# A gated cross-attention block: fewer GpSimd operations beside VectorE's, the second half's parts amid the gate parts, and the first query tile written once

## The chip, the cores and the metric

One Trainium2 chip; the program runs on 8 cores at once, each on a share of the batch, with no traffic between cores. Each core has five engines with instruction queues of their own: TensorE (PE in the profile; PEld are its weight loads), VectorE (DVE), ScalarE (ACT), GpSimd (POOL) and SyncE (SP, which here only issues DMAs). They meet only through semaphores. The metric is the device time of the slowest core in microseconds. The kernel before takes 95.0 us, the median of three runs (94.98, 95.00 and 95.43).

## The reference

A block of two residual steps on x (32 sequences of 128 tokens, 128 features), everything f32:

```python
# attention: 16 heads of width 8; query from LN(x), keys and values from ctx
q, k, v = heads(LN(x) @ Wq.T + bq), heads(ctx @ Wk.T + bk), heads(ctx @ Wv.T + bv)
scores  = where(mask == 0, -1e9, q k^T / sqrt(8))
x = x + tanh(g_xattn) * (softmax(scores) v @ Wo.T + bo)

# feed-forward: 8 slices of 16 features a token, each a token of its own
h      = LN(x) @ Wm + bm                       # t = h as rows of 16
w      = softmax(t @ expert_emb)               # 16 experts, the best 2 kept
eo     = gelu(t @ W1[e] + b1[e]) @ W2[e] + b2[e]
comb   = sum over the 2 kept experts of w * eo
x = x + tanh(g_ffn) * (comb @ Wo + bo)
```

LN is a layer norm without scale or shift. Each core has 4 sequences, that is 512 tokens.

## The kernel before

The 4 sequences are two halves `g` of two sequences (256 tokens in the free dimension, 128 features in the partitions). The code is one list of calls for each engine, written out by hand; each call is a helper that waits on semaphores and then issues one to eight instructions. There is no scheduler, so an instruction that waits holds up everything behind it in its engine's list.

The attention stage. ScalarE reads the projections out of PSUM and adds the bias: `k_bf` (bf16), `k_full` (f32), `q_full` (f32). The largest score of each query is found first, with bf16 products: `peak_mask(b, i)` and `peak_product(b, i)` on TensorE put the masked scores of sequence `b` and head quad `i` into one of two PSUM banks, and VectorE's `peak(b, i)` takes the maximum (L462). The product's left side is `q_quads`, four slots in each of which only 32 of the 128 rows are not zero; ScalarE writes one such slot of 32 rows with each call in `quads` (L830). Its right side is `k_diag`, the keys multiplied by a 0/1 column for each of the four heads in a quad (`keys_apart`, L480, VectorE). After the four maxima of a sequence, `max_turn` transposes them, VectorE's `shift(b)` spreads them (L467), and `scores(b)` with `q_diag` (f32, the queries multiplied by the same columns: `queries_apart`, spread over VectorE L487, ScalarE L840 and GpSimd L300), `score_masks` and `shifted` give the shifted scores. ScalarE's `exps` (L809) makes the probabilities, `values_sum` and `weights_sum` (L1041) sum with them.

`peak_mask` alternates between the two banks, so mask k waits for maximum k-2; the five maxima of one sequence and the next follow one another through both engines. `max_turn(b)` and `shift(b)` come after the last of them.

GpSimd has, at the same time: the bias of the values written into `v_blk` (`values`, L311), the bias row `tbo` (L316), and the split of the first expert weights into bf16 parts: `w1_left` (L320) and `w1_stk` (L324), each over 1024 elements, each waiting for a product by ScalarE (`w1_off`, L863 and L871). `pickb`, a memset of `h_stk` and the residual biases follow.

The feed-forward stage. `h_split` on ScalarE makes the bf16 high part of h and the full h; two further bf16 parts follow (`h_parts`, for the second half on GpSimd, L356 to L360). SyncE stores each part to a scratch tensor in memory as it comes (L254) and, once the three stores of a half have landed, loads all of them back spread over the partitions as `h_stk` (L261). `first_product(n)` (L1157) is the first expert product, n = 0 to 31, 16 for each half; from n = 16 it needs the second half's `h_stk`. ScalarE applies GELU to each (L907), `second_product` (L1174) follows two or three later. The gates of a half (softmax and best two) are worked out on VectorE and GpSimd; their three bf16 parts (`share_parts`, L399 to L405) are transposed on TensorE at n = 12 and n = 23 (`gates_turn`, L1102), copied by VectorE (L627), repeated over the rows (`repeat_gates`, L1121) and multiplied onto the expert outputs (L638).

## Time and profile before

| what | value |
| --- | --- |
| median of the runs | 95.0 us |
| the profiled execution's own time | 95.33 us |
| its span, slowest core (core 0) | 93.8 us |
| spans of the eight cores | 92.5 to 93.8 us |
| PE busy | 80.3 us (86%) |
| DVE busy | 65.3 us (70%) |
| ACT busy | 59.9 us (64%) |
| POOL busy | 41.6 us (44%) |
| chain that ended last, by engine | PE 59%, DMA 10%, DVE 10%, issue 10%, POOL 7% |
| granted TensorE clock, mean of core 0 | 0.998 |

The span is the time from a core's first to its last instruction; 1.53 us of the profiled execution's time lie outside it. All rows are of core 0. A row of a timeline merges neighbouring instructions of one line (x2, x3). TensorE's two halves of the end are seen in the busy shares: from about 10 us on it seldom has a gap of a microsecond, and where it has one, that gap is on the chain that ends last.

### The profile page before, as it was taken

Reading aid. Unit: us, or ns where it says so; the run is one execution under the profiler, and the core shown is the slowest. Engines: PE = TensorE matmul, PEld = TensorE weight load, DVE = VectorE, ACT = ScalarE, POOL = GpSimd, SP = SyncE. Lnnn points to the kernel's source line nnn. Section 1 sums busy time; section 2 is a strip of 40 time slices with the busy share of each in tenths; the row PEclk is TensorE's granted clock in tenths of the full one; section 3 lists DMA queues with packets and bytes.
Section 4 is the critical chain, followed back from the end, with each engine's and each line's share of the span. In section 5 each row is a group of like instructions: output and inputs, shape, how many; then the busy total and the mean of one; then the engine's idle time right before and its main releaser. Section 6 shows DMA issues by size and latency. Waiting matters only on the chain.

```text
span 93.8 us, 2304 instructions; the slowest of 8 cores (92.5 to 93.8 us)
## 1 busy us (share of the span) xinstructions
PE 80.3 (86%) x701; PEld 35.0 (37%) x710; DVE 65.3 (70%) x139; ACT 59.9 (64%) x84; POOL 41.6 (44%) x56
## 2 busy tenths in 40 slices
PE   3966969859899999988969899997599999898980
PEld 1325425213647345546532233331333432242470
DVE  1057897998476799267888747999773865488840
ACT  3243998692340080187889999999499979967110
POOL 6940470796880008100002148860847995251400
PEclk9999999999999999999999999999999999999999
DMA  1979992000000000013400002116000000000003
GB/s 5 247 156 240 356 313 92 0 3 7 0 0 17 0 0 0 7 52 115 119 7 7 3 3 84 51 33 168 7 0 0 0 0 0 3 0 7 0 11 101
DMA packets 4801, 5.20 MB, mean 55 GB/s; under 512 B 326, under 2 KB 4022, under 8 KB 4662
## 3 DMA queue, kind: packets, MB, share of 16 engines
q1 hardware_dynamic: 4646, 4.85, 18.8%
q10 hardware_dynamic: 144, 0.21, 0.8%
q8 instruction: 6, 0.10, 0.4%
q14 instruction: 5, 0.04, 0.1%
HBM read 3.98 MB, written 1.05 MB: 54 GB/s over the span
## 4 chain that ended last, share of the span: by engine, by line
PE 59%; DMA 10%; DVE 10%; issue 10%; POOL 7%; DVEq 1%; ACT 0%; POOLq 0%; SPq 0%; ACTq 0%
PE psum L1174 9%; PE psum L1041 9%; PE psum L960 8%; PE psum L1157 8%; DMA h_stk<-h_scr 5%; PE psum L1022 5%; DMA x_sb<-x 4%; PE psum L1121 3%; PE psum L981 3%; PE psum L1190 2%; POOL rs L289 2%; DMA h_scr<-h_part 2%; DVE xn L452 2%; PE psum L1032 1%; PE psum L935 1%
## 5 line engine op out<-in xcount | busy, mean ns | idle before, releaser
L907 ACT ACTIVATE hid<-psum 128x1024 f32<-128x1024 f32 x32 | 31.2, 1024 | 4.2 <-PE psum L1157 4.2
L1157 PE MATMUL psum<-h_stk,w_stk 128*128 128x512 bf16 x59 | 17.3, 381 | 2.3 <-DMA h_stk<-h_scr 1.6
L1174 PE MATMUL psum<-hid,sb_e 128*32 128x512 f32 x128 | 17.0, 604 | 0.0
L289 POOL TENSOR_TENSOR rs<-ve,minus_half 128x2 f32<-128x2 f32 x4 | 3.2, 798 | 25.1 <-DVE ve L447 25.1
L809 ACT ACTIVATE prob<-psum 128x1024 f32<-128x1024 f32 x8 | 7.8, 1023 | 10.2 <-PE psum L1032 10.2
L462 DVE TENSOR_REDUCE m_sb<-psum 128x4 f32<-128x512 f32 x16 | 10.6, 684 | 2.6 <-remote 1.5
L386 POOL TENSOR_TENSOR w_rep<-w_rep 128x512 f32<-128x512 f32 x7 | 8.8, 1278 | 5.9 <-DVE w_rep L638 3.3
L1157 PEld LDWEIGHTS psum<-h_stk,w_stk 128*128 128x128 bf16 x64 | 4.7, 97 | 15.6 <-issue 15.0
L960 PE MATMUL psum<-mask_qb,identb 128*128 128x512 bf16 x16 | 5.9, 381 | 1.2 <-DVE m_sb L462 1.2
L638 DVE TENSOR_TENSOR w_rep<-psum,prob 128x512 f32<-128x512 f32 x8 | 5.3, 681 | 2.4 <-PE psum L1121 2.0
L1121 PE MATMUL psum<-gT,repb 128*128 128x256 bf16 x32 | 5.4, 272 | 0.3 <-DVE w_rep L644 0.3
L505 DVE RECIPROCAL rden<-psum 128x128 f32<-128x128 f32 x4 | 3.8, 958 | 2.6 <-PE psum L1041 2.6
L960 PE MATMUL psum<-mask_kb,identb 128*128 128x512 bf16 x16 | 4.7, 378 | 0.4 <-issue 0.2
L981 PE MATMUL psum<-k_diag,q_quads 128*128 128x512 bf16 x13 | 4.9, 378 | 0.2 <-issue 0.2
L923 PE MATMUL psum<-warm 128*128 128x512 bf16 x8 | 3.4, 609 | 1.6 <-DVE warm L665 1.6
L1022 PE MATMUL psum<-q_diag,k_full 32*128 32x512 f32 x32 | 4.6, 640 | 0.0
L1041 PE MATMUL psum<-prob,sb_d 128*32 128x128 f32 x128 | 4.3, 276 | 0.3 <-issue 0.3
L638 DVE TENSOR_TENSOR w_rep<-psum,v_blk 128x512 f32<-128x512 f32 x4 | 2.7, 690 | 2.7 <-PE psum L1121 2.7
L1174 PEld LDWEIGHTS psum<-hid,sb_e 128*32 128x32 f32 x128 | 2.6, 108 | 5.0 <-issue 4.8
L830 ACT ACTIVATE q_quads<-psum,sb_a 32x256 bf16<-32x256 f32 x8 | 3.7, 466 | 1.0 <-PE psum L947 0.9
L1121 PEld LDWEIGHTS psum<-gT,repb 128*128 128x128 bf16 x32 | 3.0, 97 | 3.5 <-issue 0.9
L1041 PE MATMUL psum<-prob,v_blk 128*32 128x128 f32 x128 | 4.3, 276 | 0.0
(145 smaller groups left out, 143.4 us busy)
## 6 DMA issues: line engine op xcount, KB each, us to landing
sb_e<-pack_e SPq DMA_DIRECT2D x1, 1032.0 KB, 11.2
w_raw<-w SPq DMA_DIRECT2D x1, 512.0 KB, 8.9
sb_d<-pack_d SPq DMA_DIRECT2D x1, 384.0 KB, 7.8
h_scr<-h_part SPq DMA_DIRECT2D x2, 192.0 KB, 2.1
h_stk<-h_scr SPq DMA_DIRECT2D x1, 384.0 KB, 4.3
h_stk<-h_scr SPq DMA_DIRECT2D x1, 288.0 KB, 3.5
mask_qi<-mask_q SPq DMA_DIRECT2D x1, 256.0 KB, 5.7
sb_c<-pack_c SPq DMA_DIRECT2D x1, 256.0 KB, 6.5
```

Source lines behind the costliest of these rows:

```text
L386: nc.gpsimd.tensor_tensor(z[:, g, 0, f, :], z[:, g, 0, f, :], z[:, g, 1, f, :], ALU.add).then_inc(z_sum, 1)
L462: nc.vector.reduce_max(m_sb[:, b, i, 0:IN_QUAD], peak_bank[k % 2].rearrange("p (j n) -> p j n", n=S), AXX).then_inc(m_ready, 1)
L638: nc.vector.tensor_tensor(gate_rows(z, k).rearrange("p f n -> p (f n)"), rep_bank(k)[:, :], held(k), ALU.mult).then_inc(rep_read, 1)
L809: nc.scalar.activation(prob[:, b % PROB_BUFS, 2 * h:2 * h + 2, :].rearrange("p i n -> p (i n)"), psum[:, 2 * h:2 * h + 2, :].rearrange("p ...
L907: nc.scalar.activation(hid[:, n % HID_BUFS, :], psum[:, slot:slot + 2, :].rearrange("p k n -> p (k n)"), ACT.Gelu).then_inc(hid_sb, 1)
L960: mm(dst[:, :], identb[:, :], mask_tile[:, b, :].unsqueeze(1).broadcast_to([P, IN_QUAD, S]), start=True, stop=False, skip_group_check=True)
L981: mm(peak_bank[k % 2], q_quads[:, g, i, first:first + S], k_diag[:, b, :, :].rearrange("p j n -> p (j n)"), start=False, stop=True, skip_g ...
L1022: mm(score_bank[i], k_full[rows, g, first:first + S], q_diag[rows, b, :, :].rearrange("p j n -> p (j n)"), start=False, stop=False, skip_g ...
L1041: last = mm(dst[c * 32:(c + 1) * 32, :], factor(c, j), prob[:, b % PROB_BUFS, c, j * S:(j + 1) * S], start=(j == 0), stop=(j == IN_QUAD - 1))
L1121: last = mm(rep_bank(k)[:, odd * N:(odd + 1) * N], repb[:, first:first + P], gT[:, g, pair, :], start=True, stop=True)
L1157: last = mm(bank[2 * (n % 2) + k], w1_stk[:, tile * P:(tile + 1) * P], h_stk[:, g, pair, :].rearrange("p f n -> p (f n)"), start=True, sto ...
L1174: last = mm(y_bank[k % 2][t * 32:(t + 1) * 32, :], at["w2"][:, tile * 32:(tile + 1) * 32], hid[:, slot, t % 2 * 2 * N:(t % 2 + 1) * 2 * N] ...
```

## The change

On ScalarE the four 32-row writes of the first half's `q_quads` go; one write of all 128 rows to a new bf16 tile `q_bf` takes their place, and VectorE copies from it the four 32-row pieces (`queries_placed`) between `stats(1)` and the mask bias of the keys. The second half's `q_quads` stay as they were. GpSimd's two and VectorE's two `q_diag` products of the second half go to ScalarE, behind the second `w1_off`. On VectorE the three `q_diag` products of the first half and the first two `k_diag` products of the second now stand in one row ahead of `peak(0, 3)`, and the other two behind it. GpSimd's `values(0)` now also waits for `xn_ready` 2, that is for the second half's layer norm on VectorE; `w1_stk` moves behind the memset of `h_stk` and the residual biases; the first `rstd` of the second norm moves behind the small operations that followed it. On TensorE `values_sum(0)` moves behind `shifted(1)` and `peak_product(2, 1)`. In the feed-forward stage GpSimd's `h_parts(1)` moves between the first and the second instruction of `share_parts(0)`.

```diff
@@ GpSimd
-            def queries_apart(g, heads):
-...
             def values(g):
                 pool.wait_ge(v_raw_ready, g + 1)
                 if g == 0:
+                    pool.wait_ge(xn_ready, 2)
                     pool.wait_ge(v_zero, 1)
...
             values(1)
-            queries_apart(1, (0,))
             pool.wait_ge(w1_off_ready, 1)
             nc.gpsimd.tensor_tensor(w1_left[:, :], w1_raw[:, :], w1_off[:, :], ALU.add).then_inc(w1_left_ready, 1)
-            queries_apart(1, (2,))
-            pool.wait_ge(w1_off_ready, 2)
-            pool.wait_ge(w1_left_ready, 1)
-            nc.gpsimd.tensor_tensor(w1_stk[:, :], w1_left[:, :], w1_off[:, :], ALU.add).then_inc(w1_ready, 1)
             pool.wait_ge(e_in, 16)
             nc.gpsimd.tensor_copy(pickb[:, :], at["pick"]).then_inc(pick_ready, 1)
-            pool.wait_ge(w1_ready, 1)
+            pool.wait_ge(w1_left_ready, 1)
...
                 residual_bias(g, x2[:, g, :], x_of[g], tbo, xn_ready, xb_ready)
-            rstd(0, ve2, rs2, ln2_ve, ln2_rs)
+            pool.wait_ge(w1_off_ready, 2)
+            nc.gpsimd.tensor_tensor(w1_stk[:, :], w1_left[:, :], w1_off[:, :], ALU.add).then_inc(w1_ready, 1)
...
                 nc.gpsimd.tensor_copy(t["parts"][:, :, 0, :], t["share"][:, :, :]).then_inc(part_ready, 1)
+                if g == 0:
+                    h_parts(1)
                 pool.wait_ge(part_ready, 3 * g + 1)
...
             share_parts(0)
-            h_parts(1)
@@ VectorE
+            def queries_placed():
+                dve.wait_ge(q_high, 1)
+                dve.wait_ge(quads_zero, 1)
+                for i in range(QUADS):
+                    rows = slice(32 * i, 32 * (i + 1))
+                    nc.vector.tensor_copy(q_quads[rows, 0, i, :], q_bf[rows, :]).then_inc(quads_ready[0], 1)
...
             stats(1, x_of[1], bn1, mv1, ve1, ln1_bn, ln1_mv, ln1_ve)
+            queries_placed()
             mask_bias(mask_ki, mask_kb, mk_in, mk_ready)
             peak(0, 0)
             norm1(1)
             peak(0, 1)
             peak(0, 2)
-            queries_apart(0, (0,))
-            keys_apart(1, (0,))
-            queries_apart(0, (1,))
+            queries_apart(0, (0, 1, 2))
+            keys_apart(1, (0, 1))
             peak(0, 3)
-            queries_apart(0, (2,))
-            keys_apart(1, (2, 1))
+            keys_apart(1, (2, 3))
             shift(0)
             peak(1, 0)
             peak(1, 1)
-            keys_apart(1, (3,))
             peak(1, 2)
-            queries_apart(1, (1,))
             peak(1, 3)
             peak(2, 0)
             shift(1)
-            queries_apart(1, (3,))
@@ ScalarE
             v_copy(0)
-            quads(0, (0,))
+            with_bias(0, q_bf[:, :], q_bank[0], q_ps, C_BQ, q_high)
             queries(0)
-            quads(0, (1,))
+            keys_high(1)
             keys(1)
-            quads(0, (2,))
-            keys_high(1)
             v_copy(1)
-            quads(0, (3,))
             queries_apart(0, (3,))
...
             nc.scalar.activation(w1_off[:, :], w1_left[:, :], ACT.Copy, scale=col(C_W1B)).then_inc(w1_off_ready, 1)
+            queries_apart(1, (0, 1, 2, 3))
             exps(1, 0)
@@ TensorE
             scores(1)
-            values_sum(0)
             peak_mask(2, 1)
             shifted(1)
             peak_product(2, 1)
+            values_sum(0)
             weights_sum(0)
```

VectorE, from the second half's first norm to `shift(0)`. `xn` is the norm, `m_sb` a maximum, `shifts` what `shift` writes. Before:

```order
L452 TENSOR_SCALAR xn<-sb_c,mv1,rs1 128x128 [waits ln1_rs]
L452 TENSOR_SCALAR xn<-sb_c,mv1,rs1 128x128
L462 TENSOR_REDUCE m_sb<-psum 128x4 [waits peak_ps] x2
L487 TENSOR_SCALAR q_diag<-q_full,sb_a 128x2x128 [waits q_all]
L480 TENSOR_SCALAR k_diag<-k_bf,sb_a 128x2x128 [waits k_high]
L487 TENSOR_SCALAR q_diag<-q_full,sb_a 128x2x128 [waits q_all]
L462 TENSOR_REDUCE m_sb<-psum 128x4 [waits peak_ps]
L487 TENSOR_SCALAR q_diag<-q_full,sb_a 128x2x128 [waits q_all]
L480 TENSOR_SCALAR k_diag<-k_bf,sb_a 128x2x128 [waits k_high]
L480 TENSOR_SCALAR k_diag<-k_bf,sb_a 128x2x128
L467 TENSOR_TENSOR shifts<-psum,sb_a 128x512 [waits mT_ps]
```

The same stretch now:

```order
L443 TENSOR_SCALAR xn<-sb_c,mv1,rs1 128x128 [waits ln1_rs]
L443 TENSOR_SCALAR xn<-sb_c,mv1,rs1 128x128
L453 TENSOR_REDUCE m_sb<-psum 128x4 [waits peak_ps] x2
L478 TENSOR_SCALAR q_diag<-q_full,sb_a 128x2x128 [waits q_all]
L478 TENSOR_SCALAR q_diag<-q_full,sb_a 128x2x128 x2
L471 TENSOR_SCALAR k_diag<-k_bf,sb_a 128x2x128 [waits k_high]
L471 TENSOR_SCALAR k_diag<-k_bf,sb_a 128x2x128
L453 TENSOR_REDUCE m_sb<-psum 128x4 [waits peak_ps]
L471 TENSOR_SCALAR k_diag<-k_bf,sb_a 128x2x128 [waits k_high]
L471 TENSOR_SCALAR k_diag<-k_bf,sb_a 128x2x128
L458 TENSOR_TENSOR shifts<-psum,sb_a 128x512 [waits mT_ps]
```

Five products stand ahead of the fourth maximum instead of three, and two behind it instead of three.

GpSimd in the same stretch: `v_blk` is `values`, `w1_left` and `w1_stk` the long ones. Before:

```order
L311 TENSOR_TENSOR v_blk<-hT,sb_d 128x8x4x8 [waits v_raw_ready,v_zero,d_in]
L316 TENSOR_SCALAR tbo<-sb_d,tgx 128x128 [waits tanh_ready]
L311 TENSOR_TENSOR v_blk<-hT,sb_d 128x8x4x8 [waits v_raw_ready]
L300 TENSOR_SCALAR q_diag<-q_full,sb_a 128x2x128 [waits q_all]
L320 TENSOR_TENSOR w1_left<-w1_raw,w1_off 128x1024 [waits w1_off_ready]
L300 TENSOR_SCALAR q_diag<-q_full,sb_a 128x2x128 [waits q_all]
L324 TENSOR_TENSOR w1_stk<-w1_left,w1_off 128x1024 [waits w1_off_ready,w1_left_ready]
L326 CAST pickb<-sb_e 128x576 [waits e_in]
```

And now:

```order
L306 TENSOR_TENSOR v_blk<-hT,sb_d 128x8x4x8 [waits v_raw_ready,xn_ready,v_zero,d_in]
L311 TENSOR_SCALAR tbo<-sb_d,tgx 128x128 [waits tanh_ready]
L306 TENSOR_TENSOR v_blk<-hT,sb_d 128x8x4x8 [waits v_raw_ready]
L314 TENSOR_TENSOR w1_left<-w1_raw,w1_off 128x1024 [waits w1_off_ready]
L316 CAST pickb<-sb_e 128x576 [waits e_in]
L321 MEMSET h_stk 32x2048 [waits w1_left_ready,v_sb,tb_ready,pick_ready]
L327 TENSOR_TENSOR x2<-x0_sb,tbo 128x256 [waits h_zero,tb_ready,xn_ready]
```

`w1_left` no longer stands behind a `q_diag` product that waits for the second half's queries; only `w1_off_ready` holds it. `pickb` and the memset follow it at once.

GpSimd at the gates of the first half (`parts0`, `share_left0`) and the parts of the second half's h. Before:

```order
L399 CAST parts0<-share0 128x16x16 [waits share_ready]
L401 TENSOR_TENSOR share_left0<-share0,parts0 128x256 [waits part_ready]
L403 CAST parts0<-share_left0 128x16x16 [waits left_ready]
L405 TENSOR_TENSOR parts0<-share_left0,parts0 128x16x16 [waits part_ready]
L356 TENSOR_TENSOR h_left<-hT,h_part 128x256 [waits h_full]
L358 CAST h_part<-h_left 128x256 [waits h_rest]
L360 TENSOR_TENSOR h_part<-h_left,h_part 128x256 [waits h_mid]
```

And now:

```order
L389 CAST parts0<-share0 128x16x16 [waits share_ready]
L346 TENSOR_TENSOR h_left<-hT,h_part 128x256 [waits h_full]
L348 CAST h_part<-h_left 128x256 [waits h_rest]
L350 TENSOR_TENSOR h_part<-h_left,h_part 128x256 [waits h_mid]
L393 TENSOR_TENSOR share_left0<-share0,parts0 128x256 [waits part_ready]
L395 CAST parts0<-share_left0 128x16x16 [waits left_ready]
L397 TENSOR_TENSOR parts0<-share_left0,parts0 128x16x16 [waits part_ready]
```

Three instructions change places with three.

## Rows read from the trace of the kernel before

**Rows 1.** Chain that ended last, core 0: start us, us, what.

```profile
11.45 0.62 issue
12.07 0.43 DVE xn L452
...
17.54 0.39 PE psum L1032 x4
...
19.97 0.69 DVE m_sb L462
...
25.14 1.08 PE psum L1041 x32
```

**Rows 2.** Timeline of GpSimd, 10 to 27 us: start, us, engine line op, tiles, [idle before].

```profile
10.24 0.77 POOL L289 TENSOR_TENSOR rs<-ve,minus_half 128x2 f32<-128x2 f32 x1 [3.37 <-DVE ve L447]
11.34 0.72 POOL L311 TENSOR_TENSOR v_blk<-hT,sb_d 128x256 f32<-128x256 f32 x1 [0.33 <-DMA sb_d<-pack_d]
12.04 0.61 POOL L316 TENSOR_SCALAR tbo<-sb_d,tgx 128x128 f32<-128x128 f32 x1
...
17.84 2.12 POOL L320 TENSOR_TENSOR w_left<-w_raw,w_off 128x1024 f32<-128x1024 f32 x1
...
21.84 2.13 POOL L324 TENSOR_TENSOR w_stk<-w_left,w_off 128x1024 bf16<-128x1024 f32 x1 [0.97 <-ACT w_off L871]
...
24.89 1.80 POOL L333 MEMSET h_stk<- 32x2048 f32 x1 [0.24 <-POOL pickb L326]
```

**Rows 3.** Timeline of VectorE, 13 to 25 us.

```profile
13.61 0.34 DVE L487 TENSOR_SCALAR q_diag<-q_full,sb_a 128x256 f32<-128x256 f32 x1
13.87 0.28 DVE L480 TENSOR_SCALAR k_diag<-k_bf,sb_a 128x256 bf16<-128x256 bf16 x1
...
14.84 0.69 DVE L462 TENSOR_REDUCE m_sb<-psum 128x4 f32<-128x512 f32 x1 [0.44 <-PE psum L981]
...
16.32 0.69 DVE L467 TENSOR_TENSOR shifts<-psum,sb_a 128x512 bf16<-128x512 f32 x1
...
18.32 1.73 DVE L480 TENSOR_SCALAR k_diag<-k_bf,sb_a 128x256 bf16<-128x256 bf16 x1
...
23.13 0.99 DVE L487 TENSOR_SCALAR q_diag<-q_full,sb_a 128x256 f32<-128x256 f32 x1
```

**Rows 4.** Timeline of TensorE: one row at 20 us, the others from 60 to 68 us.

```profile
20.80 0.38 PE L960 MATMUL psum<-mask_qb,identb 128*128 128x512 bf16 x1 [1.00 <-DVE m_sb L462]
...
60.73 0.61 PE L1102 MATMUL psum<-identb,parts 128*128 128x128 bf16 x8
...
64.11 1.06 PE L1174 MATMUL psum<-hid,sb_e 128*32 128x512 f32 x8
66.75 0.38 PE L1157 MATMUL psum<-h_stk,w_stk 128*128 128x512 bf16 x1 [1.57 <-DMA h_stk<-h_scr]
```

**Rows 5.** Timeline of ScalarE, 13 to 27 us.

```profile
13.55 0.37 ACT L797 COPY xT<-psum 128x256 f32<-128x256 f32 x1
13.82 1.15 ACT L863 ACTIVATE w_off<-w_raw,sb_a 128x1024 bf16<-128x1024 f32 x1
...
18.03 1.94 ACT L809 ACTIVATE prob<-psum 128x1024 f32<-128x1024 f32 x2 [0.76 <-PE psum L1032]
...
20.49 1.15 ACT L871 ACTIVATE w_off<-w_left,sb_a 128x1024 bf16<-128x1024 f32 x1
```

**Rows 6.** Timeline of ScalarE, 61 to 68 us.

```profile
65.28 0.69 ACT L911 ACTIVATE prob<-psum,sb_a 128x512 f32<-128x512 f32 x1
67.27 1.02 ACT L907 ACTIVATE hid<-psum 128x1024 f32<-128x1024 f32 x1 [1.30 <-PE psum L1157]
```

**Rows 7.** Timeline of GpSimd, 54 to 61 us.

```profile
56.20 0.68 POOL L401 TENSOR_TENSOR share_left<-share,parts 128x256 f32<-128x256 f32 x1
...
58.19 0.85 POOL L356 TENSOR_TENSOR h_left<-hT,h_part 128x256 f32<-128x256 f32 x1
```

**Rows 8.** Busy time by stretch: stretch, its us, PE, PEld, DVE, ACT, POOL busy (instructions), granted clock, DMA share, GB/s.

```profile
61.00:67.00 6.00, 4.42 (x35) 1.50 (x33) 6.00 (x10) 4.94 (x7) 2.85 (x6) 1.00 0.29 77
```

More of the change, by code:

```diff
@@ L127, in build @@
         k_bf = sb("k_bf", HALF, BF16)
+        q_bf = sb("q_bf", [P, N], BF16)
         h_part = sb("h_part", [P, HALVES, 3, N], BF16)
@@ L186, in build @@
         diag_ready = [sem(f"diag_ready{g}") for g in range(HALVES)]
-        xT_ps, xT_sb, q_ps, q_all = (sem(n) for n in ("xT_ps", "xT_sb", "q_ps", "q_all"))
+        xT_ps, xT_sb, q_ps, q_high, q_all = (sem(n) for n in ("xT_ps", "xT_sb", "q_ps", "q_high", "q_all"))
         q_diag_ready = [sem(f"q_diag_ready{g}") for g in range(HALVES)]
@@ L294, in _ @@
             rstd(1, ve1, rs1, ln1_ve, ln1_rs)
-            def queries_apart(g, heads):
-                pool.wait_ge(q_all, g + 1)
-                for j in heads:
-                    nc.gpsimd.tensor_scalar(q_diag[:, g * SEQ:(g + 1) * SEQ, j, :], q_full[:, g, :].rearrange("p (b n) -> p b n", n=S),
-                                            col(C_HEAD + j), None, ALU.mult).then_inc(q_diag_ready[g], 1)
             def values(g):
@@ L330, in _ @@
             pool.wait_ge(pick_ready, 1)
-            for g in range(HALVES):
-                pool.wait_ge(q_diag_ready[g], IN_QUAD)
             nc.gpsimd.memset(h_stk[H_STACK:P, :, :, :].rearrange("p g f n -> p (g f n)").bitcast(F32), 0.0).then_inc(h_zero, 1)
@@ L349, in _ @@
             nc.gpsimd.tensor_scalar(tbf[:, :], at["bf"], tgf[:, 0:1], None, ALU.mult).then_inc(tb_ready, 1)
+            rstd(0, ve2, rs2, ln2_ve, ln2_rs)
             ranks = at["rank"].unsqueeze(1).broadcast_to(TK)
```

## The prediction

> **What bounds the kernel now.** I read the busy times by stretch first, then the chain that ended last, then the timelines of the engines at the places where the chain leaves TensorE. TensorE is busy for 86% of the span and is where the chain spends most of it, so what can be won is TensorE's gaps, and what can be lost is new ones. In the front the chain leaves TensorE for single waits, later for one long stretch over VectorE, GpSimd and the load that ends ahead of the TensorE row at 66.75 [rows 4]. The change touches three places.
>
> First, the second half's norm. On the chain VectorE's second `xn` piece waits 0.62 us before it starts at 12.07 [rows 1]. GpSimd's `v_blk` runs from 11.34 to 12.06 [rows 2]: the piece starts when that ends.
>
> Second, the maxima of sequence 1. A `k_diag` product, 0.28 us by itself, is 1.73 us long at 18.32 and ends at 20.05 [rows 3]; GpSimd's `w1_left` runs from 17.84 to 19.96 [rows 2]. The maximum behind it is on the chain at 19.97 [rows 1], and TensorE stands idle for 1.00 us before 20.80 [rows 4]. A `q_diag` product, 0.34 by itself, is 0.99 long at 23.13 and ends at 24.12 [rows 3], behind `w1_stk`, 21.84 to 23.97 [rows 2].
>
> So in this trace a VectorE product out of and into SBUF that comes while a GpSimd operation runs is held until that operation ends and slips in at the change to GpSimd's next one: three times out of three, each time one VectorE instruction for one change. Maxima and `shifts` read PSUM and are not held, but they stand in the same list behind what is.
>
> Third, the second half's `h_stk`. TensorE waits 1.57 us for its load before 66.75 [rows 4].
>
> **The front: new places of the products.** I follow VectorE and GpSimd from the end of the second norm on. The four copies of `queries_placed` are bf16, 256 elements, and have no row; the nearest is the bf16 `k_diag` product of the same length, 0.28 us alone and about 0.2 in a row (bounds 0.1 and 0.3). Four cost 0.8 ahead of `peak(0, 0)`; some 0.35 of it was waiting for TensorE before, so the maximum and the norm behind it start about 0.45 later. `values(0)` now waits for the norm, so the 0.62 wait shrinks to the 0.12 of an undelayed pair: 0.50 back. The norm ends at about 12.4 instead of 12.50 [rows 1]. No gain, no loss; the bounds are 12.2 and 12.8.
>
> GpSimd from there. A wait ended by another engine costs it 0.20 (ScalarE's `w1_off` ends 20.49 + 1.15 = 21.64 [rows 5], `w1_stk` starts at 21.84 [rows 2]). `values(0)` 12.6 to 13.3, `tbo` to 13.9, `values(1)` to 14.6, with the lengths 0.72 and 0.61 of [rows 2]. `w1_left` now waits for `w1_off` alone. ScalarE's copy of xT started 13.55 - 12.50 = 1.05 after the norm and `w1_off` 0.27 behind that, for 1.15 [rows 5]: 13.45, 13.72, end 14.87. With 0.20 `w1_left` runs from 15.07 to 17.2, and not at 17.84 as before.
>
> VectorE from there. Two maxima at a pitch of 0.6 put its first product at 13.5. `tbo` holds it until 13.9; `values(1)` holds the second until 14.6; the third `q_diag` follows 0.26 later, at 14.85 (the pitch of 13.61 to 13.87 [rows 3]), the first `k_diag` at 15.1, the second at 15.3. `w1_left` has started at 15.07. The first `k_diag` is a draw, the second is too late: it is held to 17.2, and `peak(0, 3)` behind it starts at about 17.4 instead of 14.84 [rows 3]. If both are held, the second also waits for `pickb`, which ends at 17.9 (its length, about 0.7, is what lies between the end of `w1_stk` at 23.97 and the 0.24 idle before the memset at 24.89 [rows 2]), and the maximum starts at 18.1. I take 17.4: 2.55 us late.
>
> What hangs on this maximum: `peak_mask(1, 1)`, `max_turn(0)` and all of TensorE's list behind them, `shift(0)`, `shifted(0)`, ScalarE's first `exps`. With the two products behind the maximum free, `shifted(0)` goes from 17.54 [rows 1] to 20.1. From `shifted(0)` to the start of `weights_sum(0)` at 25.14 [rows 1] it was 7.60, and 1.00 of that was the idle of [rows 4], which goes, since no product stands among these maxima any more. So `weights_sum(0)` starts at 20.1 + 6.6 = 26.7: 1.55 later. The bounds of this term in the forecast: 0.8 late (the maximum at 16.7) to 2.3 late (18.1).
>
> Does ScalarE take over as the bound? Its `exps` start 0.49 after `shifted(0)` and take 1.94 [rows 5], then a quad (0.4 to 0.5), `w1_off` 1.15 [rows 5] and the four new `q_diag` products, each between the 0.37 of a copy of 256 elements [rows 5] and the 0.69 of one of 512 [rows 6]. That is 5.5 to 6.9 after `shifted(0)`, the next `exps` end at 7.5 to 8.8, and the first TensorE instruction that needs the last of it, the mask of `score_masks(2, 1)`, comes at about 8.7. It is hidden, with little to spare at the dear end. The move of `values_sum(0)` behind `shifted(1)` is what makes room for this; by itself TensorE does the same work in another order, so I cost it at nothing. `w1_stk` is late by several microseconds but needed only at 45. The four `q_diag` products of the second half are needed at 31.
>
> **The second half's h.** GpSimd's three gate instructions take 58.19 - 56.20 = 1.99 us [rows 7], and `h_parts(1)` no longer waits for them. Its three stores and the load on SyncE's queue move with it, 1.99 earlier each; the load then lands before TensorE is free, since the wait was only 1.57 [rows 4]. TensorE is through at 65.17 (64.11 + 1.06), so `first_product(16)` can start at 65.2. ScalarE is free at 65.97 (65.28 + 0.69) and started its GELU at 67.27 [rows 6]: 1.30 earlier. TensorE has hardly a gap after that, so the gain is between 1.30 and 1.57 unless something else is late. Two things may be. The gate parts end 2.0 to 2.2 later than 58.2, at 60.4, and TensorE takes them at 60.73 [rows 4]: 0.3 to spare, lost if VectorE gets in the way. And VectorE is busy for 6.00 of the 6 us from 61 to 67 [rows 8], so the repeats of n = 18 meet it just in time. I take 1.4, with bounds 0.8 and 1.57.
>
> **The sum.** 1.55 - 1.40 = +0.15 on the profiled execution's 93.8 us of span and 1.53 outside it, 95.33: 95.48. That execution is 0.33 above the median of 95.0, so I forecast 95.2. About 0.5% (0.48 us) is what a measurement of this kernel can tell from no change. The forecast's own range, with the bounds of both terms, is 94.3 to 96.2.
>
> **Rivals.**
>
> Only the products behind the maximum are caught. If VectorE gets more than one instruction in at each of GpSimd's changes, all five are through before 15.07 and `peak(0, 3)` is on time. For: nothing in the trace shows two waiting in a row, so "one for one" rests on single cases. Against: `v_blk` took its turn between two neighbouring `xn` pieces [rows 1, 2]. The last two `k_diag` products then meet `w1_left` and `pickb`, and `shift(0)` starts at 18.1 instead of 16.32 [rows 3]; 0.4 of this is slack, `shifted(0)` is at 18.9, `weights_sum(0)` at 25.5, 0.4 late. With the second term: -1.0, 94.0 us.
>
> Nothing is caught. If `w1_off` comes late or products do not wait for GpSimd as I read it, `shifted(0)` is at 17.4, `weights_sum(0)` starts at 24.0, and the 1.15 won add to the 1.4: 92.5 us. Against it speak three stalls that end with a GpSimd operation.
>
> The memset catches `shift(0)`: the slower side. In the forecast the third `k_diag` is asked for at 18.0 and the last at 18.2, and GpSimd's memset of `h_stk` starts 0.24 behind `pickb`, at 18.15, for 1.80 us [rows 2]. If it holds VectorE, the last product waits to 19.95, `shift(0)` starts at 20.15, `shifted(0)` at 21.0 and `weights_sum(0)` at 27.6, 2.45 late: +1.05, 96.0 us. It decides the sign from the point where a product is asked for after 18.15. For: the order. Against: the operations that held VectorE here all read SBUF, and no row has a product beside a memset. The Trainium skill ("SBUF — State Buffer", "Who interferes with whom") has a GpSimd instruction that only writes leave a two-input VectorE instruction alone, but lets any GpSimd instruction block one in a two-port mode; by that the memset would hold the product and the time would be that of this rival.
>
> The same page lists copies among the instructions that can enter such a mode; by it the four new copies could stand behind `rstd`, and the sum would be some 0.3 higher. In this trace `rs` at 10.24 took 0.77 [rows 2] and no product came beside it, so 0 to 0.5 us on the norm's end is covered by the bound 12.8 above.
>
> **How the numbers follow.** The forecast has 0.50: its race at 15.1 to 15.3 is decided by pitches that rows show, but by only 0.2 us. The rival with only `shift(0)` caught has 0.20, nothing caught 0.13, the memset 0.17. Of the forecast's half, 0.07 lie below 94.5, 0.27 within 0.5%, 0.16 above. Faster: 0.07 + 0.20 + 0.13 = 0.40; same 0.27; slower 0.16 + 0.17 = 0.33. The range 92.9 to 96.4 leaves out part of the case with nothing caught and the dearer end of the memset.
>
> **What would show it.** In the timeline of VectorE a `q_diag` or `k_diag` product of 1.5 us or more between 14.5 and 17.5 that ends with `w1_left`, `peak(0, 3)` behind it after 17, and TensorE idle for over 2 us just then. No `k_diag` or `q_diag` longer than 0.5 us after 18, and no idle microsecond of TensorE at 20. `rs` and the copies at 10.2 show whether they meet. GpSimd's `h_left` straight after the first `parts`, and no wait of `first_product` for the load. The forecast is wrong if `w1_left` starts after 15.5, if products of 0.3 us run beside it, or if the gate turn at n = 12 waits for GpSimd and gives the second gain back.

## The result and the profile after

The changed kernel takes 96.6 us, the median of four runs (96.52, 96.58, 96.63 and 97.25), where the one before takes 95.0. The ratio is 1.0167, with a 95% interval from 1.013 to 1.0203: slower by 1.6 us. The forecast was 95.2, which is no clear change, with its own range up to 96.2 and the whole range up to 96.4; it gave a slower kernel 0.33. So a clear loss came where none was forecast, and its size lies outside the range. An execution can fall in a slower state, in which the cores of one die show a lower clock; of the runs behind the medians below one counts as such, 97.26 us in the kernel with the memset late, and without it that median is 96.91.

The profiled execution took 97.25 us; its slowest core, core 2, spans 95.7 us. Spans of the cores and the granted clock of TensorE, mean of each:

```profile
core 0: 94.2 us, clock 1.000
...
core 2: 95.7 us, clock 0.964
...
```

Cores 0, 4 and 5 kept their clock and end within 94.2 us; the four longest spans (94.9 to 95.7) all belong to cores that did not. In the kernel before no core was below 0.998. The page of after shows where it fell (row 1 is the busy shares of the engines, then the granted clock in 40 slices, 9 being full):

```profile
PE 85.1 (89%) x710; PEld 36.6 (38%) x710; DVE 66.1 (69%) x141; ACT 59.6 (62%) x85; POOL 39.8 (42%) x54
...
PEclk9999999755899999999999999999999999999999
```

TensorE is busy for 85.1 us where it was busy for 80.3, with the same work. A busier engine is no better used here: the same matmuls last longer, as is shown below.

**The front.** VectorE of after, core 2, as a timeline (start us, us, engine line op, tiles; the answer to [rows 3]). Core 2 is a good partner for core 0 of before, since its second norm is transposed on TensorE at 12.84 us in both:

```profile
9.95 0.97 DVE L487 COPY q_quads<-q_bf 32x256 bf16<-32x256 bf16 x4
...
11.89 0.59 DVE L443 TENSOR_SCALAR xn<-sb_c,mv,rs 128x128 f32<-128x128 f32 x2
...
13.60 1.38 DVE L478 TENSOR_SCALAR q_diag<-q_full,sb_a 128x256 f32<-128x256 f32 x3
14.90 2.82 DVE L471 TENSOR_SCALAR k_diag<-k_bf,sb_a 128x256 bf16<-128x256 bf16 x2
17.64 0.68 DVE L453 TENSOR_REDUCE m_sb<-psum 128x4 f32<-128x512 f32 x1
18.24 1.47 DVE L471 TENSOR_SCALAR k_diag<-k_bf,sb_a 128x256 bf16<-128x256 bf16 x2
19.63 0.67 DVE L458 TENSOR_TENSOR shifts<-psum,sb_a 128x512 bf16<-128x512 f32 x1
```

And GpSimd of the same core (the answer to [rows 2]):

```profile
12.75 0.72 POOL L306 TENSOR_TENSOR v_blk<-hT,sb_d 128x256 f32<-128x256 f32 x1 [1.96 <-DVE xn L443]
13.45 0.66 POOL L311 TENSOR_SCALAR tbo<-sb_d,tgx 128x128 f32<-128x128 f32 x1
14.08 0.75 POOL L306 TENSOR_TENSOR v_blk<-hT,sb_d 128x256 f32<-128x256 f32 x1
14.91 2.12 POOL L314 TENSOR_TENSOR w_left<-w_raw,w_off 128x1024 f32<-128x1024 f32 x1
16.97 0.66 POOL L316 CAST pickb<-sb_e 128x576 bf16<-128x576 f32 x1
17.76 1.80 POOL L321 MEMSET h_stk<- 32x2048 f32 x1
```

Read the two together. A timeline row merges neighbours, so here are the third `q_diag` and the first pair of `k_diag` products of VectorE, core 2, in shorter windows, one row for each:

```profile
14.17 0.81 DVE L478 TENSOR_SCALAR q_diag<-q_full,sb_a 128x256 f32<-128x256 f32 x1
14.90 2.21 DVE L471 TENSOR_SCALAR k_diag<-k_bf,sb_a 128x256 bf16<-128x256 bf16 x1
...
17.03 0.69 DVE L471 TENSOR_SCALAR k_diag<-k_bf,sb_a 128x256 bf16<-128x256 bf16 x1
```

The `q_diag` ends at 14.98, just after `values(1)` (14.83). The first `k_diag` ends at 17.11, just after `w1_left` (17.03), the second at 17.72, just after `pickb` (17.63): each held by one operation. The fourth maximum starts at 17.64, where it was at 14.84 [rows 3]. The second pair lasts from 18.24 to 19.71, and the memset ends at 19.56: it held them too. What TensorE makes of it, core 2 (the answer to [rows 4]; in brackets the idle time before and what ended it):

```profile
18.46 0.59 PE L953 MATMUL psum<-mask_qb,identb 128*128 128x512 bf16 x1 [2.65 <-DVE m_sb L453]
...
19.19 2.09 PE L1015 MATMUL psum<-q_diag,k_full 32*128 32x512 f32 x8
```

and core 4, which kept its clock:

```profile
18.42 0.38 PE L953 MATMUL psum<-mask_qb,identb 128*128 128x512 bf16 x1 [2.65 <-DVE m_sb L453]
...
18.88 1.14 PE L1015 MATMUL psum<-q_diag,k_full 32*128 32x512 f32 x8
```

The idle time is 2.65 us on every one of the eight cores. Behind it the same eight matmuls take 2.09 us on one core and 1.14 on the other. The busy times by stretch give the reason; the column after POOL's is the granted clock. Core 2:

```profile
18.00:20.00 2.00, 1.53 (x6) 0.80 (x10) 2.00 (x4) 0.00 (x0) 1.73 (x2) 0.50 0.00 0
20.00:22.00 2.00, 2.00 (x13) 0.22 (x5) 0.97 (x3) 0.00 (x0) 1.23 (x2) 0.50 0.03 8
...
24.00:26.00 2.00, 2.00 (x12) 0.89 (x14) 0.93 (x3) 1.95 (x4) 0.00 (x0) 0.83 0.00 0
```

and core 4:

```profile
18.00:20.00 2.00, 1.58 (x11) 0.60 (x11) 2.00 (x4) 0.00 (x0) 1.73 (x2) 1.00 0.00 0
```

At 0.50, that is 1.2 GHz, core 2 needs 2.09 us for the eight matmuls that take 1.14 at 2.4 GHz; its clock comes back only between 24 and 26 us.

**The second half's h.** GpSimd of after, core 2 (the answer to [rows 7]), has `h_left` straight behind the first of the gate parts:

```profile
59.10 0.40 POOL L389 CAST parts<-share 128x256 bf16<-128x256 f32 x1
59.54 0.67 POOL L346 TENSOR_TENSOR h_left<-hT,h_part 128x256 f32<-128x256 f32 x1
```

TensorE's gate turn follows at 64.25 without a wait, and the first product of n = 16 at 68.61, also without one:

```profile
64.25 0.61 PE L1095 MATMUL psum<-identb,parts 128*128 128x128 bf16 x8
...
68.61 0.60 PE L1150 MATMUL psum<-h_stk,w_stk 128*128 128x512 bf16 x2
```

**The account.** Two marks on TensorE, present in both kernels, cut each core's span in three: the start of the second norm's transpose, and the start of the six matmuls of `pickb` against the first half's h (`psum<-h_part,pickb`, 42.94 us in before, core 0, and 46.58 in after, core 2). Per core, in us:

| stretch | before | after |
| --- | --- | --- |
| start to the transpose, mean of 8 cores | 12.45 (11.83 to 13.04) | 12.86 (12.53 to 13.28) |
| transpose to the first half's h, cores at full clock | 30.08 to 30.25 (all 8) | 31.88 to 31.89 (cores 0, 4, 5) |
| the same, the other cores | none | 32.58, 33.12, 33.12, 33.74, 33.81 |
| first half's h to the end, mean of 8 cores | 50.58 | 49.11 |

For the two slowest cores, core 0 of before and core 2 of after, the first stretch is equal. The second is 33.74 - 30.10 = 3.64 longer: 1.78 of it as on the full-clock cores (31.88 - 30.10), 1.86 with the clock. The third is 50.86 - 49.12 = 1.74 shorter. Together +1.90, which is 95.7 - 93.8.

### The profile page after: what moved, and what is told of

It is laid out like the page before. It is cut to its first block, busy times and chain, and to the rows that moved or that the text cites. A ratio compares the mean times of both kernels' runs of the same rounds, so it can differ in the third digit from the quotient of the medians.

```text
span 95.7 us, 2301 instructions; the slowest of 8 cores (93.9 to 95.7 us)
## 1 busy us (share of the span) xinstructions
PE 85.1 (89%) x710; PEld 36.6 (38%) x710; DVE 66.1 (69%) x141; ACT 59.6 (62%) x85; POOL 39.8 (42%) x54
## 3 DMA queue, kind: packets, MB, share of 16 engines
q1 hardware_dynamic: 4646, 4.85, 17.4%
## 4 chain that ended last, share of the span: by engine, by line
PE 69%; DVE 11%; DMA 7%; issue 5%; ACT 3%; SPq 1%; DVEq 1%; ACTq 0%
PE psum L1167 14%; PE psum L1150 13%; PE psum L1034 8%; PE psum L953 7%; DMA sb_c<-pack_c 7%; PE psum L1015 5%; PE psum L1114 4%; PE psum L974 3%; DVE k_diag L471 3%; DVE m_sb L453 2%; PE psum L1183 2%; ACT hid L900 2%; PE psum L1025 2%; PE psum L1057 1%; PE psum L1073 1%
## 5 line engine op out<-in xcount | busy, mean ns | idle before, releaser
L1150 PE MATMUL psum<-h_stk,w_stk 128*128 128x512 bf16 x64 | 18.4, 381 | 0.0
L953 PE MATMUL psum<-mask_qb,identb 128*128 128x512 bf16 x16 | 6.6, 424 | 3.1 <-DVE m_sb L453 3.1
L974 PE MATMUL psum<-k_diag,q_quads 128*128 128x512 bf16 x16 | 6.7, 426 | 0.5 <-DVE q_quads L487 0.5
L1015 PE MATMUL psum<-q_diag,k_full 32*128 32x512 f32 x32 | 5.5, 763 | 0.0
L471 DVE TENSOR_SCALAR k_diag<-k_bf,sb_a 128x256 bf16<-128x256 bf16 x8 | 5.2, 837 | 0.3 <-ACT k_bf L788 0.3
L953 PEld LDWEIGHTS psum<-mask_qb,identb 128*128 128x128 bf16 x16 | 1.6, 102 | 7.1 <-issue 6.7
```

What stands on the lines that cost most here:

```text
L471: nc.vector.tensor_scalar(k_diag[:, g * SEQ:(g + 1) * SEQ, j, :], k_bf[:, g, :].rearrange("p (b n) -> p b n", n=S), col(C_HEAD + j), None, ...
L953: mm(dst[:, :], identb[:, :], mask_tile[:, b, :].unsqueeze(1).broadcast_to([P, IN_QUAD, S]), start=True, stop=False, skip_group_check=True)
L974: mm(peak_bank[k % 2], q_quads[:, g, i, first:first + S], k_diag[:, b, :, :].rearrange("p j n -> p (j n)"), start=False, stop=True, skip_g ...
L1015: mm(score_bank[i], k_full[rows, g, first:first + S], q_diag[rows, b, :, :].rearrange("p j n -> p (j n)"), start=False, stop=False, skip_g ...
L1150: last = mm(bank[2 * (n % 2) + k], w1_stk[:, tile * P:(tile + 1) * P], h_stk[:, g, pair, :].rearrange("p f n -> p (f n)"), start=True, sto ...
```

## The experiments

The theory after the result: three terms of about +1.8 (products held), -1.5 (second half's h) and +0.8 (clock, by the median of runs), with a small one for the norm. The rivals: the clock's fall has a cause of its own; the memset makes a good part of the first term; the copies make it; the second gain is smaller than it looks. All edits are against the kernel after, except the first. The medians are of four runs each; the kernel before took 94.93 us beside the first four experiments and 95.15 beside the last four, and the ratios are to these.

### The second half's parts alone

The kernel before, with only this:

```diff
                 nc.gpsimd.tensor_copy(t["parts"][:, :, 0, :], t["share"][:, :, :]).then_inc(part_ready, 1)
+                if g == 0:
+                    h_parts(1)
...
             share_parts(0)
-            h_parts(1)
```

> The kernel before with one edit: the second half's parts of h amid the first half's gate parts. Theory H (GpSimd's three gate instructions were all that held the load back): TensorE's 1.57 us wait for h_stk goes, first_product(16) starts right behind the product before it, 1.3 to 1.6 us less than before, about 93.6 us. Rival G (the gate parts are then late): TensorE waits before the gate turn at n = 12 or for VectorE's products behind it, and the gain is under 0.8 us, above 94.2 us.

Measured: 93.87 us, ratio 0.9881 (0.9854 to 0.9908). The wait of TensorE for the load is gone; from the first half's h to the end it is 49.49 us in the mean, 1.09 less than before's 50.58. This half of the change is a gain by itself, of 1.1 us and so under the 1.40 of the forecast and the 1.3 expected here. The 1.57 of [rows 4] is core 0's, the longest of the eight: on the others this wait is 0.81 to 1.35 us, and the mean of all is 1.08, which is what was won.

### The front alone

```diff
-                if g == 0:
-                    h_parts(1)
...
             share_parts(0)
+            h_parts(1)
```

> The changed kernel with the second half's parts of h put back behind the gate parts, so the front of the change alone. Theory H and the theory of the held products together: the changed kernel's 96.6 plus the 1.4 that is given up, about 98.0 us, and 3.0 above before, with TensorE's wait of about 1.6 us for h_stk back. Rival: the load's wait had been eaten by the later front anyway, and this is no slower than the changed kernel, 96.6 us.

Measured: 98.5 us, ratio 1.0354 (1.029 to 1.0417). The idle time of 2.65 us stands on all eight cores, six of them fall in clock, and the wait for the load is back, 1.33 to 1.70 us. Its last stretch is 50.38 in the mean, so on this side the move is worth 50.38 - 49.11 = 1.27. The front by itself costs 3.4 us by the ratio (0.0354 of 94.93): it is all of the loss, where the forecast gave it 1.55. That the time is 0.5 above the 98.0 expected may lie in the clock, which fell on 6, 8, 7 and 3 cores in the four runs, where in those of the changed kernel it was 5, 6, 5 and 5; it was not tried.

### `w1_left` behind the products

```diff
             values(1)
+            pool.wait_ge(diag_ready[1], IN_QUAD)
             pool.wait_ge(w1_off_ready, 1)
             nc.gpsimd.tensor_tensor(w1_left[:, :], w1_raw[:, :], w1_off[:, :], ALU.add).then_inc(w1_left_ready, 1)
```

GpSimd waits until all four `k_diag` products of the second half are done.

> The changed kernel, with GpSimd's w1_left also waiting until VectorE has written all four k_diag products of the second half. Theory L (w1_left, pickb and the memset hold those products, and the idle TensorE behind them loses its clock): no k_diag product over 0.5 us, peak(0, 3) at about 15.3 instead of 17.6, TensorE's 2.65 us gap gone and its granted clock 1.00 at 18 to 24 us on every core; 93.1 us. Rival C (the clock falls for another cause, such as the denser work of eight cores at once, or the new list order of TensorE): the clock still falls on some cores, 94.5 us or more. Rival D (the loss is in ScalarE's four new products or the late w1_stk): little changes, above 96 us.

Measured: 93.47 us, ratio 0.9837 (0.9805 to 0.9868). VectorE of this kernel, core 1:

```profile
14.01 1.37 DVE L479 TENSOR_SCALAR q_diag<-q_full,sb_a 128x256 f32<-128x256 f32 x3
15.31 0.47 DVE L472 TENSOR_SCALAR k_diag<-k_bf,sb_a 128x256 bf16<-128x256 bf16 x2
15.70 0.68 DVE L454 TENSOR_REDUCE m_sb<-psum 128x4 f32<-128x512 f32 x1
16.30 0.47 DVE L472 TENSOR_SCALAR k_diag<-k_bf,sb_a 128x256 bf16<-128x256 bf16 x2
```

and its TensorE at the place of the idle time:

```profile
16.52 0.38 PE L954 MATMUL psum<-mask_qb,identb 128*128 128x512 bf16 x1 [0.30 <-DVE m_sb L454]
```

One wait put in takes 3.1 us off (96.6 against 93.47). The pairs take 0.47 instead of 2.82 and 1.47, TensorE waits 0.30 instead of 2.65, and the clock is 0.996 or more on every core. So what made the front dear is the meeting of these products with GpSimd's stream from `w1_left` on, with the clock's fall behind it; the four products on ScalarE and the late `w1_stk` are still there. Of what is left, the four copies cost something (below), and TensorE now waits 0.26 us for GpSimd at the gate turn on all eight cores, 0.25 to 0.27, part of what is missing to the 93.1 expected: the last stretch is 49.34 in the mean, where it was 49.11. The stretch from the transpose to the first half's h is 29.29 to 29.31 us: 2.58 less than on the full-clock cores of after, 0.8 less than in before.

### The idle time kept, the clock's fall taken away

```diff
             score_masks(0, 1)
+            pe.wait_ge(v_raw_ready, 1)
+            for _ in range(11):
+                mm(turn_bank, warm[:, 0:P], warm[:, :], start=True, stop=True)
             peak_mask(1, 1)
```

Eleven matmuls of no use, into the bank that `max_turn` writes afterwards, stand where TensorE would be idle. They add work and take no wait away.

> The changed kernel with eleven 128x512 bf16 matmuls of zeros on TensorE, 2.4 us in all, just ahead of the mask that waits for the held maximum, into a bank that is free there; everything else, the held products too, as in the changed kernel. It prices the clock alone. Theory L: the granted clock stays at 1.00 on all cores and the slowest core is as long as the changed kernel's three cores that kept their clock (93.9 to 94.2 us span): 1.4 to 1.6 less than the changed kernel, about 95.2 us. Rival C: the clock falls all the same, 96.6 us or more.

Measured: 95.88 us, ratio 1.0088 (1.0061 to 1.0115), where after has 1.0167: 0.75 us less. Expected was 95.2, worked out from the profiled execution, the longest of the four; against the medians the clock is worth about half of that. TensorE, core 3:

```profile
16.02 2.54 PE L1236 MATMUL psum<-warm 128*128 128x512 bf16 x11
18.83 0.38 PE L953 MATMUL psum<-mask_qb,identb 128*128 128x512 bf16 x1 [0.28 <-DVE m_sb L453]
...
19.30 1.14 PE L1015 MATMUL psum<-q_diag,k_full 32*128 32x512 f32 x8
```

The mask comes no earlier (5.62 us behind the transpose at 13.21, as in after: 18.46 - 12.84), but the clock is 0.998 or more everywhere, and the long stretch is 32.02 to 32.05 on all eight cores. So the fall of the clock follows from TensorE's idleness here, and not from a cause of its own. It is worth 0.75 us in the medians and up to 1.9 on a single core. The eleven matmuls make the stretch some 0.15 longer than the 31.88 of after's full-clock cores, so without them the clock's price would be nearer to 0.9, an estimate.

### All of GpSimd's stretch behind the products

```diff
             def values(g):
                 pool.wait_ge(v_raw_ready, g + 1)
                 if g == 0:
-                    pool.wait_ge(xn_ready, 2)
+                    pool.wait_ge(diag_ready[1], IN_QUAD)
```

> As the run in which w1_left waits for the four k_diag products, but the wait stands in front of values(0), in place of the wait for the second norm, so that tbo and both bias additions of the values stay clear of the products too. Theory L: the three q_diag products take 0.9 us together instead of 1.37, TensorE's remaining 0.30 us wait for the fourth maximum goes, clock 1.00; 0.3 less than that run, 93.1 to 93.2 us. Rival V (the values, now some 3 us later, are needed): TensorE waits before values_sum(0), no gain, 93.5 us or more.

Measured: 92.73 us, ratio 0.9739 (0.9704 to 0.9774). VectorE, core 7:

```profile
14.03 0.87 DVE L478 TENSOR_SCALAR q_diag<-q_full,sb_a 128x256 f32<-128x256 f32 x3
14.82 0.48 DVE L471 TENSOR_SCALAR k_diag<-k_bf,sb_a 128x256 bf16<-128x256 bf16 x2
...
15.89 0.47 DVE L471 TENSOR_SCALAR k_diag<-k_bf,sb_a 128x256 bf16<-128x256 bf16 x2
```

Now the three `q_diag` are free as well, 0.87 instead of 1.38, and TensorE no longer waits for the fourth maximum. The stretch is 28.85 to 28.87: 1.2 below before. GpSimd starts `values(0)` at 16.63 and nobody waits for it. That is what the change set out to do, and it works once the products and GpSimd don't overlap.

### `values_sum(0)` back in its old place

The kernel of the last experiment, and:

```diff
             scores(1)
+            values_sum(0)
             peak_mask(2, 1)
             shifted(1)
             peak_product(2, 1)
-            values_sum(0)
             weights_sum(0)
```

> As the kernel with all of GpSimd's operations held, with values_sum(0) back between scores(1) and the mask of (2, 1). Theory N (that move gives nothing by itself, since ScalarE's second exps has slack): within 0.2 us of that kernel. Rival M (the move hides ScalarE's four new products): ScalarE's second exps starts 1.0 us later and TensorE waits for it at the mask of score_masks(2, 1), 0.5 to 1.0 us more.

Measured: 92.59 us, ratio 0.9725 (0.969 to 0.976), the stretch 28.88 to 28.90. The intervals of the two overlap, so no worth of the move shows here, as costed. ScalarE shows why it might have been something. With the move, core 7 of the experiment before this one:

```profile
21.98 1.69 ACT L835 ACTIVATE q_diag<-q_full,sb_a 128x256 f32<-128x256 f32 x4
23.70 1.94 ACT L804 ACTIVATE prob<-psum 128x1024 f32<-128x1024 f32 x2
```

The probabilities start straight behind the four new products. Without it, core 1:

```profile
24.07 1.94 ACT L804 ACTIVATE prob<-psum 128x1024 f32<-128x1024 f32 x2 [0.62 <-PE psum L1025]
```

ScalarE has 0.62 us to spare before the same instruction, which starts later, and TensorE does not wait for it. Four products cost it 1.69, within the 4 times 0.37 to 0.69 of the forecast, and they are hidden either way. This version is the fastest measured, 2.6 us below before.

### The copies of the first `q_quads` back on ScalarE

The kernel with all of GpSimd held, and:

```diff
             stats(1, x_of[1], bn1, mv1, ve1, ln1_bn, ln1_mv, ln1_ve)
-            queries_placed()
...
-            with_bias(0, q_bf[:, :], q_bank[0], q_ps, C_BQ, q_high)
+            quads(0, (0,))
             queries(0)
-            keys_high(1)
+            quads(0, (1,))
             keys(1)
+            quads(0, (2,))
+            keys_high(1)
             v_copy(1)
+            quads(0, (3,))
```

> As the kernel with all of GpSimd's operations held, with the first half's four q_quads slots written by ScalarE out of PSUM again, in the old places, and no copies on VectorE. Theory Q (the four copies, 0.97 us, stand ahead of peak(0, 0) and the second norm and put both about 0.45 us later): TensorE's 0.47 us wait for the first maximum shrinks, the transpose of the second norm starts 0.4 us earlier, 0.3 to 0.5 us less than that kernel. Rival: ScalarE's four writes delay its copy of xT or w1_off by as much, and the time is the same within 0.2 us.

Measured: 92.99 us, ratio 0.9769 (0.9734 to 0.9805). The transpose comes at 12.21 us in the mean, against 12.93 with the copies and all else equal (and 12.64 in the kernel of the section before, which has them too): 0.4 to 0.7 earlier. Yet the time is no lower. The stretch to the first half's h is unchanged (28.86 to 28.94), and the last one is 49.9 to 50.2 instead of 49.1. On all eight cores TensorE has a wait there that the kernels with the copies don't have; core 0:

```profile
61.19 1.06 PE L1169 MATMUL psum<-hid,sb_e 128*32 128x512 f32 x8 [0.99 <-DVE prob L631]
```

VectorE ahead of it, core 0:

```profile
56.38 0.86 DVE L545 SCALAR_TENSOR_TENSOR tie<-lg_sh,sb_e 128x256 f32<-128x256 f32 x1
...
57.68 0.78 DVE L581 TENSOR_SCALAR ex<-th 128x256 f32<-128x256 f32 x1
58.38 0.95 DVE L568 TENSOR_TENSOR hot<-tie,top 128x256 f32<-128x256 f32 x1
...
60.30 0.74 DVE L631 TENSOR_SCALAR prob<-psum,sb_a 128x512 f32<-128x512 f32 x1
```

GpSimd, core 0, starts its subtraction `share_left` 0.10 ahead of the first of them:

```profile
56.28 0.67 POOL L393 TENSOR_TENSOR share_left<-share,parts 128x256 f32<-128x256 f32 x1
```

With the copies, core 7 of the kernel with all of GpSimd held, the code of this stage is the same, but VectorE is first, and its three take 0.56, 0.29 and 0.42 us:

```profile
56.83 0.56 DVE L545 SCALAR_TENSOR_TENSOR tie<-lg_sh,sb_e 128x256 f32<-128x256 f32 x1
...
57.06 0.85 POOL L393 TENSOR_TENSOR share_left<-share,parts 128x256 f32<-128x256 f32 x1
...
57.85 0.29 DVE L581 TENSOR_SCALAR ex<-th 128x256 f32<-128x256 f32 x1
58.06 0.42 DVE L568 TENSOR_TENSOR hot<-tie,top 128x256 f32<-128x256 f32 x1
```

So the copies do cost 0.4 to 0.7 us in the front, and without them as much or more is lost again 45 us later, where the two engines meet in another order. That undoing the copies brings this wait on is shown, on all eight cores; that the order of the two engines makes it is read from these rows and was not tried by an edit, and how the shift travels through the stages between, and which edit would avoid it, is open.

### The memset behind `shift(0)`

```diff
             pool.wait_ge(pick_ready, 1)
+            pool.wait_ge(shifts_ready, 1)
             nc.gpsimd.memset(h_stk[H_STACK:P, :, :, :].rearrange("p g f n -> p (g f n)").bitcast(F32), 0.0).then_inc(h_zero, 1)
```

> The changed kernel with GpSimd's memset of h_stk (and what follows it) held until the first shift has been written. It asks whether a memset that only writes holds VectorE's last two k_diag products. Theory L with the memset: the two take 0.5 us together instead of 1.47, shift(0) starts 0.4 to 0.9 us earlier, TensorE's 2.65 us gap before it and the fall of the clock stay; 0.3 to 0.9 us less than the changed kernel, 95.7 to 96.3 us. Rival W (a memset does not hold them, pickb did): the two stay at 1.0 us or more together and the time stays at 96.6 us.

Measured: 97.09 us, ratio 1.0204 (1.0142 to 1.0266). VectorE, core 5:

```profile
15.17 2.82 DVE L472 TENSOR_SCALAR k_diag<-k_bf,sb_a 128x256 bf16<-128x256 bf16 x2
...
18.52 0.47 DVE L472 TENSOR_SCALAR k_diag<-k_bf,sb_a 128x256 bf16<-128x256 bf16 x2
19.38 0.69 DVE L459 TENSOR_TENSOR shifts<-psum,sb_a 128x512 bf16<-128x512 f32 x1 [0.40 <-PE psum L993]
```

and TensorE of the same core at the gate turn:

```profile
63.80 0.61 PE L1096 MATMUL psum<-identb,parts 128*128 128x128 bf16 x8 [0.27 <-POOL parts L398]
```

Without the memset beside it the second pair takes 0.47 and not 1.47: the memset did hold it. But `shift(0)` gains little, since it then waits 0.40 for TensorE; on the one core that kept its clock the long stretch is 31.64 instead of 31.88. The memset is worth 0.24 us there, not the 0.90 that its rival put on it. Nor is the time the 95.7 to 96.3 expected: the last stretch is 49.36 in the mean instead of 49.11, since TensorE now waits for GpSimd at the gate turn on all eight cores, 0.25 to 0.27 us, which after does not. The two kernels' intervals overlap. The number of cores that fell in clock doesn't explain the time, as the profiled execution of this kernel, with seven, is 96.73, and that of after, with five, 97.25.

## Why the prediction was wrong

**The step that failed: TensorE's clock has no term.** The forecast saw that TensorE would be idle for over 2 us at the fourth maximum and priced this as lateness alone, with no term for matmuls at the lower clock behind it. In before the longest idle time between 10 us and the end was the 1.57 of [rows 4], and the clock stayed at 0.998; 2.65 was outside what its rows show. The price is 0.75 us in the medians. With it, and with nothing else mended, 95.2 becomes 95.95, inside both ranges.

**The held products: right in mechanism, 0.2 short.** The forecast had `w1_left` from 15.07 to 17.2, the second `k_diag` held, the maximum at 17.4, and 1.55 us on the path. Measured: `w1_left` from 14.91 to 17.03, both products held, the second to the end of `pickb`, the maximum at 17.64 on core 2, and 31.88 - 30.10 = 1.78 on the path. The draw at 15.1 went to GpSimd although the rows put the two starts 0.01 us apart (14.90 and 14.91). It went so on all eight cores, with starts within 0.01 us and 2.65 of idle time behind, so it was no matter of chance: VectorE's product comes right behind a `q_diag` that is itself held to the end of `values(1)`, and `w1_left` starts straight behind that end too. That is the dearer branch, which the text gave as 18.1. The three `q_diag` took 1.38 us beside GpSimd, 0.87 alone, but not as forecast: the first two are 0.36 and 0.37 long, hardly held by `tbo`, and `values(1)` holds the third, where the forecast had the second. At the memset both products of a pair came through at its end; GpSimd then stood idle for 0.27 us.

**The rival of the memset happened as well, at a quarter of its price.** It held the second pair to 19.71, and `shift(0)` started at 19.63, against 20.15 in the rival. What was missed is the cover: once the fourth maximum is late, `scores(0)` lies between it and `shifted(0)` on TensorE, 1.14 us at full clock, so a late `shift(0)` is nearly hidden. The maximum and not `shift(0)` was what the path hung on. The Trainium skill ("SBUF — State Buffer", "Who interferes with whom") says that any GpSimd instruction can block a VectorE copy or tensor-scalar product in a two-port mode, for the whole of the instruction. By that rule, the trace agrees: the pair takes 1.47 us beside the memset and 0.47 without it. In the same section of the Trainium skill the objection that the memset reads nothing counts only for a VectorE instruction with two SBUF inputs.

**The norm: no gain, no loss was wrong by some 0.4.** The wait of 0.62 did go [rows 1]: `xn` x2 takes 0.59 us at 11.89 and not 1.18. But it was core 0's; over the eight cores of before, `xn` x2 takes 0.59 to 1.22, 0.36 above 0.59 in the mean, and two cores had nothing to win. And the copies cost more than 0.45. From `ve` to the transpose it is 2.61 us in before and 3.24 in after, means of eight cores: the four copies take 0.97 (the forecast had 0.8), and on three cores they first wait 0.16 to 0.61 for ScalarE's `q_bf`, an input that the forecast didn't look at. The experiment without the copies bears the size out. 0.2 of the 0.6 was not seen at the transpose, as `ve` came 0.2 earlier in the mean of this execution (9.63 against 9.84), whose cause is open. The hold of the copies behind `rs`, which the forecast drew from that section of the Trainium skill, did not show: `rs` ran beside them, and they took 0.96 to 1.01 on every core.

**The second half's h: right in mechanism, a little too large.** Forecast 1.40, measured 1.09 on the kernel before and 1.27 on the kernel after, within the bounds 0.8 to 1.57. The size was taken from core 0's wait of 1.57, where the mean of the eight is 1.08. In the account above it is 1.47, of which the last 0.2 belong to the rest of the change (50.58 against 50.38 with the front alone). The gate turn waits for nobody in after; in two of the experiments it waits 0.26 for GpSimd, so the 0.3 that the forecast saw to spare there is real and small.

**The moves costed at nothing** (`values_sum(0)`, the four products on ScalarE, the late `w1_stk`) show no cost.

**The sum.** 1.78 for the products, 0.41 for the norm, -1.47 for the last stretch, make +0.72; with 0.75 for the clock +1.5 (with the estimate of 0.9, 1.6), and 1.6 was measured. The clock's term was missing, the norm's was put at nothing, the products' was 0.2 short, and these three errors lay on one side. The forecast's own range has a slip too: with the bounds of both terms it goes up to 95.0 + 2.3 - 0.8 = 96.5 and not 96.2; the measured 96.6 lies outside either.

## What to carry to other kernels

Where a change lets TensorE stand idle longer than any row of before shows, price the matmuls behind it at both clocks, or leave the end of the range open for it. Two engines that lock each other out should be kept apart by a wait on the last instruction that suffers, not by a reordering that leaves their starts 0.01 us apart: one such wait turned +1.6 us into -1.5, and set earlier into -2.4. When a held instruction is found, ask which instruction behind it the path hangs on, since a hold of 1.0 us behind that point cost 0.24. Where a term is read from one core's wait, look at the other seven: 0.62 and 1.57 on core 0 were 0.36 and 1.08 in the mean.

## What was not expected of the hardware

- The same idle time of 2.65 us, on cores that run the same program, left the granted clock at 1.00 on three and took it to 0.50 on five, for 3.4 us on three of them and 6.8 on two. In the profiled execution of the kernel with the memset late it fell on seven, with the front alone on six. What tells the cores apart is open.
- A memset, which reads nothing, holds bf16 VectorE products to its end (the pair at 18.24 takes 1.47 us, 0.47 without it), while GpSimd's `rs` over 2 elements a row (0.69 to 0.77 us) let four bf16 copies pass.
- Who is first decides: in the gate stage the same VectorE instructions take 0.56, 0.29 and 0.42 us in one kernel and 0.86, 0.78 and 0.95 in another, of the same code there, where GpSimd's subtraction had started 0.10 us ahead.
